# SiLU as one ScalarE function, and inverse norms applied by VectorE from PSUM, in the first pass of a delta-rule stage

**Profile.** One profiled execution on the slowest core, in us unless ns is written; L12 is line 12 of the kernel. 1 busy time (PEld: TensorE's weight loads), 2 busy tenths in 40 slices (PEclk: granted clock), 3 DMA queues, 4 the chain that ended last, 5 costly groups with the idle time before them and its releaser, 6 DMA issues. The chain is left out here.

```text
span 3369.5 us, 70775 instructions
## 1 busy us (share of the span) xinstructions
PE 2431.9 (72%) x30130; PEld 1512.9 (45%) x30131; DVE 1715.8 (51%) x2260; ACT 1246.2 (37%) x1744; POOL 378.6 (11%) x243
## 2 busy tenths in 40 slices
PE   5762188787667887088885796577777677777998
PEld 2322066677433444056663453355555533433443
DVE  4771722175635674311113434989989454774122
ACT  3662122346245654023332354333333243444232
POOL 1773000000001221300003100000000000321000
PEclk9875588798778998599998798665556588898999
DMA  3115154100110001500001233112110040000000
GB/s 122 75 75 151 31 116 102 64 1 1 37 32 0 0 1 74 189 27 28 28 28 50 86 139 135 52 44 68 44 45 18 20 131 16 0 1 0 13 19 19
DMA packets 200434, 175.26 MB, mean 52 GB/s; under 512 B 43120, under 2 KB 170688, under 8 KB 199648
## 3 DMA queue, kind: packets, MB, share of 16 engines
q1 hardware_dynamic: 197088, 162.79, 15.9%
q0 software_dynamic: 3072, 8.39, 0.8%
HBM read 101.90 MB, written 69.21 MB: 51 GB/s over the span
## 5 line engine op out<-in xcount | busy, mean ns | idle before, releaser
L1842 PE MATMUL moeC_ps_h<-moe_W,top_x_stream 128*128 x320 | 150.3, 613 | 44.3 <-ACT top_x_stream L1893 44.3
L399 PE MATMUL recB_ps_e<-recB_prod,recB_pick_head 128*32 128x224 f32 (+7 forms) x2048 | 128.2, 416 | 69.3 <-DVE recB_prod L625 66.1
L625 DVE TENSOR_TENSOR recB_prod<-recB_aq,recB_decayed 128x2048 f32<-128x2048 f32 (+14 forms) x120 | 163.6, 1363 | 16.4 <-DVE recB_decayed L619 1.0
L1941 DVE TENSOR_TENSOR top_x_stream<-moeC_ps_y,top_x_stream 128x256 f32<-128x256 f32 x40 | 17.0, 425 | 285.8 <-PE moeC_ps_y L1861 285.8
L1861 PE MATMUL moeC_ps_y<-moe_W,top_x_stream 128*128 x640 | 144.8, 379 | 2.6 <-ACT top_x_stream L1906 2.6
L450 PE MATMUL recB_ps_scan<-recB_R,recB_ZT 64*32 64x32 f32 x4096 | 102.3, 258 | 51.5 <-ACT recB_R L530 20.6
L1861 PEld LDWEIGHTS moeC_ps_y<-moe_W,top_x_stream 128*128 128x128 f32 x640 | 121.6, 190 | 35.9 <-issue 21.5
L399 PEld LDWEIGHTS recB_ps_e<-recB_prod,recB_pick_head 128*32 128x32 f32 x2048 | 76.3, 154 | 102.6 <-issue 84.7
L450 PEld LDWEIGHTS recB_ps_scan<-recB_R,recB_ZT 64*32 64x32 f32 x4096 | 92.2, 180 | 66.6 <-issue 52.2
L3097 PE MATMUL ffn_ps_h<-top_x_stream,later_w_fc 128*128 (+1 forms) x256 | 115.2, 604 | 5.0 <-ACTq L3136 5.0
L530 ACT ACTIVATE recB_R<-recB_ps_scan 64x512 f32<-64x512 f32 x128 | 70.3, 593 | 126.7 <-PE recB_ps_scan L437 126.6
(11 more groups left out here) (501 smaller groups left out, 5619.0 us busy)
## 6 DMA issues: line engine op xcount, KB each, us to landing
moe_W<-in_L_ffn_w SPq DMA_DIRECT2D x16, 1024.0 KB, 12.1
sorted_in<-top_zeros SPq DMA_DIRECT2D x1, 5120.0 KB, 26.9
top_x_stream<-sorted_in SPq DMA_DIRECT2D x40, 128.0 KB, 2.1
sorted_out<-top_x_stream SPq DMA_DIRECT2D x40, 128.0 KB, 1.7
top_x_stream<-in_x SPq DMA_DIRECT2D x1, 4096.0 KB
del_vb<-delA_vb SPq DMA_DIRECT2D x8, 512.0 KB, 2.7
del_q<-delA_y_q SPq DMA_DIRECT2D x8, 512.0 KB, 3.5
del_k<-delA_y_k SPq DMA_DIRECT2D x8, 512.0 KB, 4.3
```

The costliest lines, as they stand in the source:

```text
L399: mm = nc.tensor.matmul(out[rows32(2 * odd + a)], pick_head[:, b, :], two[:, :, C2 * b + a, :, odd, 1:1 + CH - d], start=(b == 0), stop=(b ...
L625: nc.vector.tensor_tensor(out[:, :, :, 0:1 + L], both(aq_in[q][:])[:, :, :, d - 1:CH], decayed[:, :, 0:1 + L].unsqueeze(1).to_broadcast([P ...
L1842: mm = nc.tensor.matmul(ps_h[q][:, 512 * n:512 * n + 512], rowsT[:, q, c, :], W1[:, ds(e, 1), c, 512 * n:512 * n + 512].rearrange("p e f - ...
```

**Timings so far.**

| what | value |
|---|---|
| time, median of 3 runs | 3359.01 us (3358.37 to 3365.65) |
| the profiled execution's own time | 3371.23 us |
| its span | 3369.5 us |
| busy in the span: TensorE, VectorE, ScalarE, GpSimd | 2431.9, 1715.8, 1246.2, 378.6 us |
| mean granted TensorE clock | 0.81 |
| the first pass: last GpSimd product ends, profile's clock | 277.05 us |

**Reference program.**

```python
def _l2norm(x):
    return x * jax.lax.rsqrt(jnp.sum(x * x, -1, keepdims=True) + 1e-06)

def _short_conv(x, w):
    K = w.shape[-1]
    l = x.shape[1]
    xp = jnp.pad(x, ((0, 0), (K - 1, 0), (0, 0)))
    y = sum((xp[:, j:j + l, :] * w[:, j] for j in range(K)))
    return jax.nn.silu(y)

def _delta_rule_chunkwise(q, k, v, beta):
    q = _l2norm(q)
    k = _l2norm(k)
    v = v * beta[..., None]
    kb = k * beta[..., None]
    ...

q = _short_conv(hidden_states @ Wq.T, conv_q).reshape(b, l, H, DK)
k = _short_conv(hidden_states @ Wk.T, conv_k).reshape(b, l, H, DK)
v_direct = _short_conv(hidden_states @ Wv.T, conv_v).reshape(b, l, H, DV)
beta = jax.nn.sigmoid(hidden_states @ Wb.T)
...
```

**Patch.** ScalarE computes SiLU in one function, in place for k and q and straight into the stage's values for v; the sigmoid buffers and the three products with them (two on GpSimd, one on VectorE) are gone. Exp writes the inverse norms over the sums in PSUM slots 1 and 2, and VectorE multiplies k and q by them. Those slots are free for the next projections of q and v only after these products; before, they were free after Ln. VectorE runs three of the next tile's four taps, then the finish of this tile (values x beta, the two products), then the fourth tap. GpSimd keeps k x beta alone.

```diff
--- before.py
+++ after.py
@@ -2066,7 +2066,6 @@
             head_ones = pa.sb("head_ones", [P, P])
             pre = {n: [pa.sb(f"pre_{n}{b}", [P, C2, HALO + NT]) for b in range(2)] for n in "qkv"}
             y = {n: [pa.sb(f"y_{n}{b}", [P, C2, NT]) for b in range(2)] for n in "qkv"}
-            sig = {n: pa.sb(f"sig_{n}", [P, C2, NT]) for n in "qkv"}
             nrm = {n: pa.sb(f"nrm_{n}", [P, C2, NT]) for n in "qk"}
             beta = [pa.sb(f"beta{b}", [P, C2, NT]) for b in range(2)]
             kb = [pa.sb(f"kb{b}", [P, C2, NT]) for b in range(2)]
@@ -2087,7 +2086,6 @@
             projected = {n: pa.sem(f"projected_{n}") for n in "qkv"}
             beta_done = pa.sem("beta_done")
             conv_step = {n: pa.sem(f"conv_step_{n}") for n in "qkv"}
-            sig_done = {n: pa.sem(f"sig_done_{n}") for n in "qkv"}
             silu_done = {n: pa.sem(f"silu_done_{n}") for n in "qkv"}
             sq_done = {n: pa.sem(f"sq_done_{n}") for n in "qk"}
             ln_done = {n: pa.sem(f"ln_done_{n}") for n in "qk"}
@@ -2159,12 +2157,6 @@
                     pass
 
                 def finish(n, i, b, last):
-                    for key in "kq":
-                        pool.wait_ge(sig_done[key], n + 1)
-                        nc.gpsimd.tensor_tensor(y[key][b][:], y[key][b][:], sig[key][:], ALU.mult).then_inc(silu_done[key], 1)
-                    for key in "kq":
-                        pool.wait_ge(rn_done[key], n + 1)
-                        nc.gpsimd.tensor_tensor(y[key][b][:], y[key][b][:], nrm[key][:], ALU.mult).then_inc(unit[key], 1)
                     pool.wait_ge(unit["k"], n + 1)
                     pool.wait_ge(beta_done, n + 1)
                     nc.gpsimd.tensor_tensor(kb[b][:], y["k"][b][:], beta[b][:], ALU.mult).then_inc(kb_done, 1)
@@ -2225,9 +2217,8 @@
                     act.sem_inc(sem, 1)
                     for key in "kqv":
                         act.wait_ge(conv_step[key], n * TAPS + TAPS)
-                        if key == "v":
-                            act.wait_ge(silu_done["v"], n + 1)
-                        nc.scalar.activation(sig[key][:], y[key][b][:], ACT.Sigmoid).then_inc(sig_done[key], 1)
+                        vals = VD[:, :, ds(i, 1), PAD + NT * b:PAD + NT * b + NT].rearrange("p c i t -> p c (i t)")
+                        nc.scalar.activation(vals if key == "v" else y[key][b][:], y[key][b][:], ACT.Silu).then_inc(silu_done[key], 1)
                     for key in "kq":
                         act.wait_ge(silu_done[key], n + 1)
                         nc.scalar.activation(nrm[key][:], y[key][b][:], ACT.Square).then_inc(sq_done[key], 1)
@@ -2237,8 +2228,7 @@
                     for key in "kq":
                         src, sem = slot_full(act, n, "ss" + key, last)
                         act.wait_ge(ln_done[key], n + 1)
-                        act.sem_inc(sem, 1)
-                        nc.scalar.activation(nrm[key][:], nrm[key][:], ACT.Exp, scale=-0.5).then_inc(rn_done[key], 1)
+                        nc.scalar.activation(src[:], nrm[key][:], ACT.Exp, scale=-0.5).then_inc(rn_done[key], 1)
                 skewed(act, begin, finish)
 
             @block.vector
@@ -2255,7 +2245,6 @@
                     dve.sem_inc(free[s], 1)
                 dve.sem_inc(halo_done, 3)
                 dve.sem_inc(conv_read, 2)
-                dve.sem_inc(silu_done["v"], 1)
                 dve.sem_inc(weights_ready, 1)
                 def begin(n, i, b):
                     buffers_free(dve, i, b)
@@ -2265,7 +2254,10 @@
                             nc.vector.tensor_copy(pre[key][1][:, :, 0:HALO], pre[key][0][:, :, NT:NT + HALO]).then_inc(halo_done, 1)
                     if b == 1:
                         dve.wait_ge(halo_done, i * 3 + 6)
-                    for j in range(TAPS):
+                    taps(n, b, range(0, TAPS - 1))
+
+                def taps(n, b, which):
+                    for j in which:
                         for key in "kqv":
                             if j:
                                 dve.wait_ge(conv_step[key], n * TAPS + j)
@@ -2279,18 +2271,38 @@
                                     ins = nc.vector.scalar_tensor_tensor(out=dst, in0=src, scalar=tap, in1=dst,
                                                                          op0=ALU.mult, op1=ALU.add)
                             ins.then_inc(conv_step[key], 1)
+
+                def last_tap(n, i, b):
+                    taps(n, b, range(TAPS - 1, TAPS))
                     for key in "kqv":
                         dve.wait_ge(conv_step[key], n * TAPS + TAPS)
                     dve.sem_inc(conv_read, 1)
 
                 def finish(n, i, b, last):
-                    dve.wait_ge(sig_done["v"], n + 1)
+                    dve.wait_ge(silu_done["v"], n + 1)
                     vals = VD[:, :, ds(i, 1), PAD + NT * b:PAD + NT * b + NT].rearrange("p c i t -> p c (i t)")
-                    nc.vector.tensor_tensor(vals, y["v"][b][:], sig["v"][:], ALU.mult).then_inc(silu_done["v"], 1)
-                    dve.wait_ge(silu_done["v"], n + 2)
                     dve.wait_ge(beta_done, n + 1)
                     nc.vector.tensor_tensor(vb[b][:], vals, beta[b][:], ALU.mult).then_inc(vb_done, 1)
-                skewed(dve, begin, finish)
+                    for key in "kq":
+                        dve.wait_ge(rn_done[key], n + 1)
+                        src, sem = slot_full(dve, n, "ss" + key, last)
+                        nc.vector.tensor_tensor(y[key][b][:], y[key][b][:], src[:], ALU.mult).then_inc(unit[key], 1)
+                        dve.wait_ge(unit[key], n + 1)
+                        dve.sem_inc(sem, 1)
+
+                begin(0, 0, 0)
+                last_tap(0, 0, 0)
+                with dve.Fori(0, BATCH - 1) as i:
+                    begin(i * 2 + 1, i, 1)
+                    finish(i * 2, i, 0, False)
+                    last_tap(i * 2 + 1, i, 1)
+                    begin(i * 2 + 2, i + 1, 0)
+                    finish(i * 2 + 1, i, 1, False)
+                    last_tap(i * 2 + 2, i + 1, 0)
+                begin(TILES - 1, BATCH - 1, 1)
+                finish(TILES - 2, BATCH - 1, 0, False)
+                last_tap(TILES - 1, BATCH - 1, 1)
+                finish(TILES - 1, BATCH - 1, 1, True)
 
         GSPAN = SEQ // CPG
         STEPS_A_GROUP = GSPAN // BLK
```

**Outcome.** Run time went down by 0.94%.

The changed kernel takes 3330.23 us (median of 4; 3326.23 to 3332.85) against 3360.62 us before on the same chip. The ratio is 0.9906, with a 95% interval of 0.9889 to 0.9924: 30.4 us faster. The forecast was 3330 us.

What follows compares the result with a forecast made beforehand. The prediction took two loops to bound the first pass's tile cycle, ScalarE's (24 to 26 us) and VectorE's (25 us), and took 26. Six cycles save 12 us and the drain 17: 29 us, giving 3330 us, range 3310 to 3350.

Steps and rivals of the forecast that it cites:

- first step: Tile cycle before, 28.1 us: closed by GpSimd's five products in order, then its 7.9 us wait for ScalarE's squares, Ln and Exp.
- the drain: First pass, product of k of the last tile but one to end of k x beta: 37 us before, 17 us less after.
- ScalarE's loop after: New tile cycle through ScalarE, from product of k to Exp: 24 us, 26 with TensorE slower.
- six cycles: First pass: a new cycle of 26 us saves 2 us in each of six cycles, 12 us.
- fourth table load: ScalarE, each tile: likely one more load of 1.28 us, as Silu and Sigmoid may not share a table.
- held projections: In the ScalarE loop: projections of q and v, now held until the products, 7.0 us.
- VectorE's loop after: New tile cycle through VectorE: two products, last tap, k x beta, its store, nine tap steps, values x beta: 25 us.
- k x beta held up by the taps: In the VectorE loop: last tap 4.0 us, then k x beta, held up by the taps, 2.3 us.
- strongest way to a slower time: TensorE at half clock in held projections and head sums: cycle 32 us, about 3367 us in all; chance of slower 0.05.

**Why the prediction came true in its size, and where its reasons did not.**

The changed kernel is 30.4 us faster than before (3330.23 against 3360.62 us; ratio 0.9906, 0.9889 to 0.9924), and 3330 us was forecast. The size is near, but the account of the cycle behind it was wrong in its first step. That step was not in the sum, since the cycle before was taken from the trace as it stood (28.1 us). That the sum came out near is in part luck: its terms missed by 1.5 us one way and 3 us the other.

**The main cause is SiLU as one function.** Put into the kernel before alone, with the norm products left on GpSimd and the taps unsplit, it gave a ratio of 0.9912 (0.9886 to 0.9938), and the pass ended at 254.03 us of the trace, with the whole change at 254.02 and before at 281.18. The other half of the change, products from PSUM on VectorE with split taps but Sigmoid and its three products kept, took 1.0106 of the time before (1.0085 to 1.0127). On top of SiLU that half added nothing that these runs can tell from zero; products from PSUM and split taps were not run apart from each other. The halves do not add up, and the parts of the first do not either: SiLU of v alone ended the pass 6.4 us earlier, of k and q alone 3.5 us earlier, of all three 27.2 us.

**What closed the cycle before.** The prediction said GpSimd's five products in order and its wait of 7.9 us for ScalarE. That step failed. It took the 9 us of the product of k as work, though alone it takes 2.3; with that, the same chain is some 21.4 us long (28.1 less 6.7), an estimate from the trace of before, and cannot close a cycle of 28. With SiLU of v alone GpSimd kept its five products and ScalarE got a table load more, and the cycle fell from 28.0 to 26.8 us. With SiLU of k and q alone two products of 2.35 us left GpSimd, and it stayed at 28.0 us in the second and third tile; the pass then turned irregular, and its last taps ended 4.5 us later than before. The cycle was VectorE's: taps 14.4 us, 2.2 until the held product of k ends, q x norm 3.3, k x beta 3.3, its store 4.8. The mark of it stood in the trace of before: VectorE waited 7.0 us for that store in every tile, while the Exp of k, done at 128.89 us, was of use only when the taps ended at 135.74 us. So the sigmoid products of k and q cost the cycle nothing by their length. They mattered by what they met: the start of the taps (with SiLU of v alone, 1.2 us a tile), and in the drain.

**Where the gain came from.** With SiLU alone the cycle is 25.6 us. VectorE's product with the sigmoid of v was 2.9 us in the stretch in which GpSimd's last two products run. Without it k x beta takes 2.35 us instead of 3.3, and values x beta is stored 2.1 us before the next store instead of 0.5; the store which VectorE waits for lands 2.9 us after its issue instead of 4.7. With SiLU of k and q alone, where that product stayed, k x beta took 3.1 us and its store still 4.6 and 4.7. So the last taps ended 18.1 us earlier (247.8 to 229.8). Behind the last taps of the last tile 9.1 us went (33.4 to 24.3), since k and q reach Square without GpSimd (8.0 us with SiLU of k and q alone). With the whole change the last taps ended 14.6 us earlier, and behind them it is 12.6 us (33.4 to 20.8).

**ScalarE's loop after.** The prediction had 24 us, or 26 with TensorE slower, and took 26; it is 25.2 us. From the first start of the product of k to the seventh the six cycles took 164.7 us before (75.47 to 240.13) and 151.1 after (74.58 to 225.70): 13.5 us less, where 12 were forecast. This count begins at starts of an instruction that is held for a varying time. From end to end of the same product the six cycles took 168.2 us before and 151.1 after, 17.0 us less, or 2.8 a tile where 2 were forecast; counted so, the first product has 6.0 us of the gain and the drain only 5.3. The fourth table load came as forecast, at 1.28 us. From one product of k to the next the trace of after has 9.5 us up to the copy of v (forecast 9.2), 2.5 for load and beta (2.3), 4.7 for load and three SiLU (4.4), 1.9 for two squares (2.1), 4.0 for load and two Ln (3.5) and 2.5 for load and Exp (2.3), in the cycle from 74.58 to 99.70 us. The largest miss is the wait of 0.5 us for the second head sum. The held projections were rightly in the loop: with the norms in SBUF the cycle was 23.9 us. The Trainium skill, "ScalarE: Activation LUTs", section "Table sets: the hidden batching unit", says that tables are loaded as named sets of functions and not one by one; the trace agrees, with a load ahead of the first SiLU behind the Sigmoid of beta. But most of this load was hidden: with Sigmoid in the place of SiLU, which leaves out the load and the multiplication by the argument, the cycle was still 24.9 us. In that trace TensorE's projection of b, which waits for beta to be read and then takes 5.1 to 6.7 us (3.6 us for eight such matmuls at a granted clock of 1.00), holds the head sums, and ScalarE waits 0.6 to 2.3 us for the first of them.

**VectorE's loop after.** The prediction had 25 us, with k x beta held up by the taps. That step failed: the product starts at 101.00 us, 1.6 us ahead of the last tap, and takes 2.35 us; the tap is held instead (1.96 us for two, not 1.40). From the second tile on VectorE had 3.3 to 4.6 us to spare a tile, waiting for Exp.

**The drain.** 17 us less was forecast between the product of k of the last tile but one and the end of k x beta, and it was 14.0 (36.9 to 22.9). The last tap ended 7.5 us after the start of that product and not 6.5, and from there to the end of k x beta it took 15.4 us and not 13: ScalarE waited 1.63 and 1.24 us for head sums, the first of which took 3.78 us after 13.1 us in which TensorE was idle, where it took 1.98 us in the cycle of 193 to 198 us. The granted clock was 0.50, the lower level of 1.2 GHz, during that head sum (235.3 to 239.1 us) and 1.00 in the same step of the cycle (193 to 198 us). The strongest way to a slower time, TensorE at half clock in the held projections and in all head sums, came true only here and in the projection of b: the held projections took 3.60 to 3.70 us for eight matmuls, and before 3.60. The head sums of the cycle even got faster, 1.9 to 2.0 us each after; before, the first of a tile took up to 3.8 us (at 204.15 us of its trace, behind 3.60 us in which TensorE was idle).

The terms of the trace are 0.9 us at the first product, 13.5 in six cycles and 14.0 in the drain, less 1.3 us more between the end of k x beta and the next pass: 27.1 us (27.2 unrounded), where 29 were forecast. That the medians differ by 30.4 us asks for no cause of its own: 27 us lies inside the interval of the ratio, which is 25.5 to 37.3 us, and all that comes after the pass, which no kernel here changes, varied by 11 us between profiled executions (3077.1 to 3088.3).

**What to carry to other kernels.**

Follow the wait that recurs in every cycle (here VectorE's 7.0 us for one store) round to itself before naming the engine that closes the loop; a long instruction whose end coincides with another engine's work, like the 9 us product of k, is held and not busy, and its start says nothing. Where VectorE and GpSimd work on the same tiles, an operation taken off one of them is worth what it was holding up on the other and in the queue of stores, so halves of a change are not to be summed: one gave all of the gain, and the other alone lost 1.1%. A loop with slack on one engine can drift: with SiLU of k and q alone the product of k started a little earlier against the taps in each tile, changed from being held to holding, and then the last taps of the pass ended 4.5 us later than before (252.3 against 247.8 us), although two products had been taken away.

**What the runs showed of the hardware.**

- A GpSimd product and a VectorE operation with all its operands in SBUF (a tap, or a product) excluded each other, and the one that ran first kept the other out, over several instructions in a row. GpSimd's product of 2.34 us took 8.99, 10.08 and 13.67 us when it began in back-to-back taps. When it began first, and two more products stood behind it, two VectorE taps took 5.11 us instead of 0.88. The Trainium skill, "SBUF — State Buffer", section "Who interferes with whom", calls the ports that the two engines share an exclusive lock; the traces agree.
- With one operand in PSUM, VectorE's product took 1.22 us beside a running GpSimd product, which took 2.35 us; with both in SBUF it took 3.36 us. That PSUM keeps the two engines apart here was worth 2.1 us on one instruction.
- In the kernel after, a load of ScalarE's table took 1.28 us, with no more than 0.02 us on either side of it when the operands were ready (the Square of q ends at 93.21 us, the load starts at 93.22, Ln at 94.52). From start to start it cost 1.40 us, since Square and Ln start 2.35 us apart and two Squares 0.95. The Trainium skill, "ScalarE: Activation LUTs", section "What ACT_TABLE_LOAD costs", gives about 2.66 us for a switch, a drain included; the trace has half of that, and the measurement decides.
- The time from issue to landing of a store of 512 KB went with what had been issued just ahead of it: 4.6 to 4.7 us as the last of four issued within 2.1 us, 2.9 us when it was issued 2.1 us after the one before.
